# First-stage transposes in four banks of their own, statistics and normalization in a new order

## The edit

The sixteen transposes of a group are four units in a row, placed ahead of a projection that doesn't read them, and go to the four banks `ps_s` and `ps_p`, which the score matmuls use later; the first two score steps wait for the last of them to be read. The three side banks turn among the other units alone. ScalarE writes the high part first and then the scaled rows over their own PSUM bank, where VectorE reads them (the SBUF tile `h_full` is gone). The next group's statistics follow directly on a group's last low part on VectorE; reciprocal and offset are taken later (`group_factors`). ScalarE's normalization moves to `NORM_AFTER`, ahead of the weights' high parts, and the splits of the weights move to `HIGH_AT` and `LOW_AT`.

```diff
-BEFORE = [("T", 0, 0), ("T", 0, 1), ("T", 0, 2), ("T", 0, 3), ("G", 0, 0), ("G", 0, 1), ("GQ",),
-          ("T", 1, 0), ("T", 1, 1), ("Q", 0, 0), ("QT",), ("KT", 0), ("T", 1, 2), ("T", 1, 3), ("Q", 0, 1), ("G", 1, 0), ("G", 1, 1),
-          ("T", 2, 0), ("T", 2, 1), ("K", 0, 0), ("KT", 1), ("T", 2, 2), ("T", 2, 3), ("K", 0, 1), ("G", 2, 0), ("G", 2, 1),
-          ("T", 3, 0), ("T", 3, 1), ("K", 0, 2), ("KT", 2), ("T", 3, 2), ("T", 3, 3)]
-NORM_AFTER = {("T", k, 3): k + 1 for k in range(GROUPS - 1)}
+def group_turns(k):
+    return [("T", k, c) for c in range(HC)]
+
+BEFORE = (group_turns(0) + [("G", 0, 0), ("G", 0, 1), ("GQ",)] + group_turns(1) + [("Q", 0, 0), ("QT",), ("KT", 0), ("Q", 0, 1), ("G", 1, 0), ("G", 1, 1)]
+          + group_turns(2) + [("K", 0, 0), ("KT", 1), ("K", 0, 1), ("G", 2, 0), ("G", 2, 1)] + group_turns(3) + [("K", 0, 2), ("KT", 2)])
+
+NORM_AFTER = {("T", 0, 3): 1, ("KT", 0): 2, ("KT", 1): 3}
+STATS_AFTER = {("T", 0, 3): 1, ("T", 1, 3): 2, ("T", 2, 3): 3}
...
+SIDE_BANKS = 3
+RING = [u for u in SIDE if u[0] != "T"]
+SIDE_BANK = {u: n % SIDE_BANKS for n, u in enumerate(RING)}
+BANK_HELD_BY = {u: RING[n - SIDE_BANKS] for n, u in enumerate(RING) if n >= SIDE_BANKS}
+BANK_HELD_BY.update({("T", k, c): ("T", k - 1, c) for k in range(1, GROUPS) for c in range(HC)})
...
-SPLIT_BEFORE = {("T", 2, 3): ["V0"], ("T", 3, 3): ["K1"], ("G", 3, 1): ["Q1"]}
+HIGH_AT = {("T", 0, 3): "Q0", ("KT", 0): "K0", ("KT", 1): "V0", ("KT", 2): "K1", ("G", 3, 1): "Q1"}
+LOW_AT = {("Q", 0, 1): "K0", ("K", 0, 1): "V0", ("K", 0, 2): "K1", ("G", 3, 1): "Q1"}
...
         def bank(u):
-            return banks[NUMBER[u] % len(banks)]
+            return (ps_s + ps_p)[u[2]] if u[0] == "T" else banks[SIDE_BANK[u]]
...
                 for u in BEFORE:
-                    if u == ("T", 2, 3):
-                        pool.wait_ge(rstd_done, 2 * 4)
                     side(u)
-                    if u == ("T", 1, 3):
-                        pool.wait_ge(rstd_done, 2 * 3)
-                        w.low(pool, "K0")
...
-                        nc.scalar.activation(h_full[:, c % 2, :], bank(u)[:, :], ACT.Identity, bias=shift, scale=scale)
-                        nc.scalar.activation(hT(k)[0][:, c, :], bank(u)[:, :], ACT.Identity, bias=shift, scale=scale).then_inc(side_high, 1)
+                        nc.scalar.activation(hT(k)[0][:, c, :], bank(u)[:, :], ACT.Identity, bias=shift, scale=scale)
+                        nc.scalar.activation(bank(u)[:, :], bank(u)[:, :], ACT.Identity, bias=shift, scale=scale).then_inc(side_high, 1)
...
-                    for name in SPLIT_BEFORE.get(u, []):
-                        w.high(act, name, (side_done, last_use(name)))
+                    if u in NORM_AFTER:
+                        normalize(NORM_AFTER[u])
+                    if u in HIGH_AT:
+                        w.high(act, HIGH_AT[u], (side_done, last_use(HIGH_AT[u])) if HIGH_AT[u] not in ("Q0", "K0") else None)
...
                 def side(u, chunks=(0, 1, 2, 3)):
                     kind, n, out = u[0], NUMBER[u], bank(u)
-                    if n >= len(banks):
-                        pe.wait_ge(side_read, n - len(banks) + 1)
+                    if u in BANK_HELD_BY:
+                        pe.wait_ge(side_read, NUMBER[BANK_HELD_BY[u]] + 1)
...
+                    if i < 2:
+                        pe.wait_ge(side_read, NUMBER["T", GROUPS - 1, HC - 1] + 1)
...
-                            nc.vector.tensor_tensor(lo[:, c, :], h_full[:, c % 2, :], f32(hi[:, c, :]), ALU.subtract).then_inc(side_read, 1)
+                            nc.vector.tensor_tensor(lo[:, c, :], src[:, :], f32(hi[:, c, :]), ALU.subtract).then_inc(side_read, 1)
...
                 for u in BEFORE[HC - 1:]:
                     side(u)
+                    if u in STATS_AFTER:
+                        group_stats(STATS_AFTER[u])
                     if u in NORM_AFTER:
-                        group_stats(NORM_AFTER[u])
+                        group_factors(NORM_AFTER[u])
```

More of the change, by code:

```diff
@@ L214 @@
 NUMBER = {u: n for n, u in enumerate(SIDE)}
+SIDE_BANKS = 3
[3 more added lines that the diff above has]
+BANK_HELD_BY.update({("T", k, c): ("T", k - 1, c) for k in range(1, GROUPS) for c in range(HC)})
 ROPED = [u for u in SIDE if u[0] in ("Q", "K", "G", "GQ")]
 HIGHED = [u for u in SIDE if u[0] in ("T", "G", "V", "KT", "QT", "TK", "TQ")]
-TURNED = [u for u in SIDE if u[0] == "T"]
 def weight_of(u):
@@ L317, in stage_attention @@
             vg = sb("vg", [P, SLOTS, 2, 2 * D], F32R, first)
-            h_full = sb("h_full", [P, 2, GT * P], F32, first)
             kg_tok = sb("kg_tok", [P, GT, P], F32, first)
@@ L360, in stage_attention @@
         ffn_hi, ffn_lo = [ffn_parts[:, i * HC * OWN * P:(i + 1) * HC * OWN * P].rearrange("p (c n) -> p c n", c=HC) for i in range(2)]
-        banks = [(hold if i == NUMBER[AFTER[-1]] % 3 else keep).enter_context(nc.psum_tensor(f"side{i}", [P, 512], F32)) for i in range(3)]
-        last_sums = banks[NUMBER[AFTER[-1]] % len(banks)]
+        last_bank = SIDE_BANK[AFTER[-1]]
+        banks = {i: (hold if i == last_bank else keep).enter_context(nc.psum_tensor(f"side{i}", [P, 512], F32))
+                 for i in (last_bank, *(i for i in range(SIDE_BANKS) if i != last_bank))}
+        last_sums = banks[last_bank]
         ps_s = [keep.enter_context(nc.psum_tensor(f"ps_s{i}", [P, 512], F32)) for i in range(2)]
@@ L394, in hT @@
             return (hT0_hi, hT0_lo) if k == 0 else (hTg_hi, hTg_lo)
-        g_rows = h_full[:, 0, 0:OWN * P]
+        g_rows = turn[:, 0, 0, 0:OWN * P]
         def g_width(qt, ch):
@@ L502, in side @@
                         nc.gpsimd.tensor_tensor(out, t1[:, 0:n], t2[:, 0:n], ALU.add).then_inc(rope_done, 1)
-                    for name in SPLIT_BEFORE.get(u, []):
-                        w.low(pool, name)
+                    if u in LOW_AT:
+                        w.low(pool, LOW_AT[u])
                 pool.memset(eps[:, :], EPS).then_inc(eps_ready, 1)
@@ L577, in side @@
                         _, k, c = u
-                        t = TURNED.index(u)
                         if k == 0:
                             act.wait_ge(scale_ready, c + 1)
-                        if t >= 2:
-                            act.wait_ge(side_read, NUMBER[TURNED[t - 2]] + 1)
                         if k >= 2:
@@ L626, in _ @@
                         w.high(act, "G", halves=(u[2] - 1,))
[L627 to L632, removed]
                 def g_exponent(hd, qt, ch):
@@ L1042, in group_stats, with group_factors @@
                     joined(k, GT - 1)
+                def group_factors(k):
                     dve.wait_ge(std_done, k + 1)
@@ L1155, in _ @@
                 group_stats(0)
+                group_factors(0)
                 dve.wait_ge(rstd_done, 2)
```

## What the kernel has to compute

```python
mod = (silu(c) @ wmod).reshape(1, 6, 1, -1)
sa, ca, ga, sb, cb, gb = ...                      # six rows of 512; the gates ga, gb are kept away from zero
h = layernorm(x) * (1 + ca) + sa                  # x: 1 x 2048 x 512
q, k, v = h @ Wq.T, h @ Wk.T, h @ Wv.T            # 32 heads of 64
q, k = rope(q), rope(k)
# heads 0-29: blocks of 256 queries, keys from 128 ahead of the block, causal; heads 30, 31: all keys, causal
x = x + ga * (attention(q, k, v) @ Wo.T + bo)
h = layernorm(x) * (1 + cb) + sb
g = silu(h @ w_gate) * (h @ w_up)                 # 512 -> 2048; of every four the two largest by size are kept
x = x + gb * (keep_two_of_four(g) @ w_down)
```

## The kernel as it stood

| | |
|---|---|
| median of 3 runs | 375.29 us (373.44 to 376.69) |
| the profiled execution | 373.54 us, span of its slowest core 371.7 us |
| TensorE matmul busy | 324.0 us (87%) |
| VectorE busy | 281.9 us (76%) |
| ScalarE busy | 231.6 us (62%) |
| GpSimd busy | 132.0 us (36%) |
| matmul busy, 50 to 60 us / 60 to 70 us | 6.91 us / 9.49 us |
| granted TensorE clock there | 0.78 / 0.88 |
| matmul busy, 70 to 80 us / 80 to 90 us | 7.06 us / 9.47 us |
| granted TensorE clock there | 0.80 / 0.86 |

### One profiled run, no edit

How to read it: one execution, slowest core, us unless ns; L and a number is a source line. 1 busy time by engine, 2 the same in 40 slices (tenths; PEclk the granted TensorE clock), 3 DMA queues, 4 the chain that set the end, 5 groups by cost and what they waited for, 6 DMA issues and landing times. The chain is left out here.

```text
span 371.7 us, 5838 instructions; the slowest of 8 cores (368.0 to 371.7 us)
## 1 busy us (share of the span) xinstructions
PE 324.0 (87%) x1883; PEld 266.6 (72%) x1883; DVE 281.9 (76%) x741; ACT 231.6 (62%) x470; POOL 132.0 (36%) x85
## 2 busy tenths in 40 slices
PE   0429978979889989999999999999989689899995
PEld 0329676857657968888888888888867568678883
DVE  1863564645766789988997799988987778898984
ACT  3455773726389676787587968889758354763420
POOL 0046263446500018757256433845658000000000
PEclk9999996969999999999999999999999999999999
DMA  7999273030300083280207333333332129535001
GB/s 177 301 307 313 71 210 115 0 113 2 114 2 0 2 272 131 82 276 14 78 3 196 116 115 99 128 115 115 115 113 60 55 74 287 220 118 209 0 0 56
DMA packets 12125, 44.34 MB, mean 119 GB/s; under 512 B 1088, under 2 KB 4160, under 8 KB 8640
## 3 DMA queue, kind: packets, MB, share of 16 engines
q1 hardware_dynamic: 10944, 39.78, 33.4%
q10 hardware_dynamic: 1152, 4.19, 3.6%
HBM read 43.45 MB, written 0.52 MB: 118 GB/s over the span
## 5 line engine op out<-in xcount | busy, mean ns | idle before, releaser
L135 POOL TENSOR_TENSOR w_lo<-w_raw,w_hi 128x1024 fp32r<-128x1024 f32 (+1 forms) x36 | 81.4, 2282 | 48.3 <-ACT w_hi L123 31.2
L793 PE MATMUL side<-w_hi,hT_hi 128*128 128x512 f32 (+3 forms) x152 | 42.9, 408 | 12.1 <-DVE hT_lo L1139 7.6
L712 ACT ACTIVATE prob<-prob,negmax 128x256 f32<-128x256 f32 (+1 forms) x60 | 33.4, 561 | 14.2 <-DVE negmax L1228 14.2
L123 ACT ACTIVATE w_hi<-w_raw 128x1024 fp32r<-128x1024 f32 (+1 forms) x40 | 38.5, 1010 | 5.8 <-DMA w_raw<-wq 5.8
L793 PE MATMUL side<-w_lo,hT_hi 128*128 128x512 f32 (+3 forms) x152 | 39.5, 385 | 0.0
L793 PE MATMUL side<-w_hi,hT_lo 128*128 128x512 f32 (+3 forms) x152 | 39.4, 384 | 0.0
L793 PEld LDWEIGHTS side<-w_hi,hT_hi 128*128 128x128 f32 x152 | 26.8, 207 | 17.3 <-DVE hT_lo L1139 8.0
L502 POOL TENSOR_TENSOR k_tok<-rope_parts 128x512 f32<-128x512 f32 (+1 forms) x12 | 15.1, 1259 | 63.6 <-DVE rope_parts L1058 63.6
L1228 DVE CUSTOM_DVE_ANT_0 prob<-ps_s,mask_sb 128x256 f32<-128x256 f32 (+1 forms) x60 | 26.9, 487 | 10.5 <-PE ps_s L927 10.5
L793 PEld LDWEIGHTS side<-w_lo,hT_hi 128*128 128x128 f32 x152 | 29.1, 205 | 4.8
L793 PEld LDWEIGHTS side<-w_hi,hT_lo 128*128 128x128 f32 x152 | 29.0, 204 | 4.8
(11 more groups left out here) (234 smaller groups left out, 836.2 us busy)
## 6 DMA issues: line engine op xcount, KB each, us to landing
xg<-x_groups SPq DMA_DIRECT2D x16, 256.0 KB, 9.1
w_raw<-wo SPq DMA_DIRECT2D x4, 1024.0 KB, 5.0
w_raw<-wq SPq DMA_DIRECT2D x3, 1024.0 KB, 5.8
w_raw<-wk SPq DMA_DIRECT2D x3, 1024.0 KB, 9.2
w_raw<-wv SPq DMA_DIRECT2D x3, 1024.0 KB, 5.8
w_late_raw<-wd SPq DMA_DIRECT2D x3, 1024.0 KB, 6.4
w_mod<-wmod SPq DMA_DIRECT2D x4, 512.0 KB, 9.3
rope_sb<-wmod ACTq DMA_DIRECT2D x4, 512.0 KB, 6.6
```

What stands on the lines that cost most here:

```text
L123: self.nc.scalar.activation(self.parts(u)[0][:, part, 0:n], raw[:, part, 0:n], ACT.Copy).then_inc(self.hi_done, 1)
L135: self.nc.gpsimd.tensor_tensor(self.parts(u)[1][:, part, 0:n], self.raw_place(u)[0][:, part, 0:n], f32(self.parts(u)[0][:, part, 0:n]), AL ...
L712: nc.scalar.activation(row, row, ACT.Exp, bias=negmax[:, c:c + 1], scale=-1.0, accum_out=den[:, c:c + 1]).then_inc(exped, 1)
L793: last = nc.tensor.matmul(out, left[a][:, c, left_cols], right[b][:, c, right_cols], start=(k == 0), stop=(k == 3 * n_chunks - 1))
```

## On the chip

The edit saved 0.58% of the run time.

The kernel after takes 372.84 us, the kernel before 375.13 us (medians of 20 runs each). The ratio is 0.9942, with a 95% interval of 0.9917 to 0.9966, so some 2.2 us faster.

The account below looks back on a forecast made before the run. The prediction took TensorE to set the first stage's pace, let down by buffers: 11 us won, less 4.6, 2.4 and 1.7, leaves 2.3 us, kept to the end. It gave 372.6 us, between 369.0 and 376.2 us.

Parts of the forecast that it names:

- its two large terms: For the first stage: about 11 us won by the transposes' own banks, and 4.6, 2.4 and 1.7 us put back.
- the two waits of the third group of rows and the two of the fourth: TensorE's waits of 1.20 and 1.73 us per group for VectorE's rope products, in shared side banks; claimed to go.
- this wins 11 us: First stage: both gaps, about 3 us each, and some 2.5 us each of half clock go, about 11 us.
- the two gaps: TensorE's bank waits in the third group and one group later, about 3 us each, claimed to go.
- the first gap: New TensorE gap of 4.6 us ahead of the second query projection, for the bank the first projection's rope frees.
- the next group: One group after the first new gap, the same order on VectorE was to hold TensorE 1.7 us.
- the clock falls in the first gap: Granted clock expected to fall in the new gap ahead of the second query projection, for 2.4 us more.
- these put 8.7 us back: First stage: new gap of 4.6 us, its clock fall of 2.4, and 1.7 us one group later.
- the gain is kept to the end: After the first stage the order is as before, so its gain was taken as kept.
- The strongest way to a slower kernel: Clock also falls in the second new gap and weights' high parts come late: 2.5 and 2 us, ending near 377 us.
- the second gap: New TensorE wait one group after the first, 1.7 us; a clock fall there was feared to cost 2.5 us.
- The weight arriving late: ScalarE, with normalization now ahead of the weights' high parts, delivers these late; feared to cost 2 us.

## Looking back

### Why the forecast time was right, and its two large terms were not

The main cause of the measured 2.2 us: in the old order the four banks of the transposes are worth about 6 us, and the new order of the work gives some 4 us of it back. The largest part of this is one new wait of 4.6 to 5.5 us, ahead of the second query projection, for a bank that VectorE frees only behind the statistics. With the banks alone, in the old order, the kernel took 368.95 us (ratio to before 0.9841, 0.980 to 0.9881), against 372.84 us for the whole change (0.9942) and 1.0031 for the new order without the banks. From the first projection to the first score matmul the median core takes 59.2 us before, 52.2 with the banks alone, 56.8 after. With the statistics moved behind the rope and nothing else changed (the rope-first kernel) it takes 54.3, so this order explains 2.5 of the 4.6 us. That kernel has two single times without an interval, 368.76 and 368.71 us, as long as the banks alone.

- That the banks end the two waits of the third group of rows and the two of the fourth (1.20 and 1.73 us each time) was right: none of them is left after.
- That this wins 11 us, two gaps of 3 us and two stretches at half clock of 2.5 us, was too much: the banks alone shorten the stretch by 7.0 us. Of these, waits are 3.3 (8.2 to 4.9), where about 6 were forecast for the two gaps. With the bank free, the key projection still waits 1.16 us for its weight's low part, and the fourth group's key transposes 1.66 us for GpSimd's sum of the rope. The clock's share was read on the slowest core, where each fall lasted longest: before, the third group's fell on six of the eight cores and the fourth's on five, at 1.3 to 2.4 us each. By the medians this is 1.4 us in the projections (19.7 to 18.3), not 5. What the forecast left out is 1.6 us in the transposes of rows: with a wait after every four or so they took 7.3 us in all, and in groups of about eight, with fewer waits between, 5.7.
- That the first projection's rope, now behind the low parts and the statistics, holds the next projection's bank, was right in place, and for the first gap in size: 4.6 us were forecast, 4.88 us measured on core 0. In the next group it was 2.50 us instead of 1.7. With the rope put ahead of the statistics, and nothing else changed, the first became 2.2 to 2.8 us, the second went, and the stretch became 2.5 us shorter. That the clock falls in the first gap came true as well, on all eight cores.
- That these put 8.7 us back was too much again: after is 4.6 us behind the banks alone (56.8 - 52.2). The new waits are 7.4 us on core 0 (6.3 by the forecast), but the sum of waits rises by only 4.2 at the median (4.9 to 9.1): all other waits together, among them those for the weight and for the key transposes, shrink to 1.7 us. And the fallen clock costs 1.4 us instead of 2.4 on core 0, where the projection after the gap takes 4.28 us (46.58 to 50.86) against 2.88 at full clock (58.64 to 61.52), and 1.3 to 2.0 us over the cores.
- So 11 less 8.7 gave 2.3 us, and 7.0 less 4.6 gave 2.4. The forecast of 372.6 us met the measured 372.84 because two terms were oversized by nearly as much, not because each was known. What the whole change moves in sums: waits up by 0.9 us, the rows' transposes down by 1.8, the Q, K and V projections down by 0.5, the other transposes by 0.3, and the global projections by 0.4, nearly all of it in their first block, which varies by more than that from core to core in each kernel. The step that failed is the same in both terms: a wait was priced at its full length and at the worst core's clock, without asking which wait stands next behind it.
- That the gain is kept to the end held: 282.9 us follow the stretch on core 0 before, and 283.0 after; the medians of the cores are 284.4 and 283.2.
- The strongest way to a slower kernel, the clock falling in the second gap too, came true on three cores. On 1, 6 and 7 the projection behind the first gap took 4.8 to 4.9 us (the others 4.2 to 4.35), and the global projection behind the second took 7.2 to 7.3 us (the others 5.8), 1.5 us more, where 2.5 were feared. Their stretch is 58.2 to 58.6 us against 56.3 to 56.9, though 1 us of this lies in the first block of global projections, ahead of both gaps. They are the three with the longest spans (368.3 to 370.8 us, the others 364.3 to 366.2); on cores 1 and 6 some 3 us of that arise behind the stretch. The weight arriving late, feared at 2 us, cost 0.2 to 0.4 us.

The Trainium skill describes both the clock and the order on VectorE. Its page "TensorE: Matmul & The Clock Gate", section "A second HAM failure mode: psum-queue depth-cycling", tells of a kernel that cycles through PSUM banks, idles briefly between groups of matmuls, and pays for it by a clock that goes up and down. This case agrees: with the three shared banks the granted clock falls to 0.50 after the waits and the projections of the stretch take 19.7 us; with the transposes' own banks it stays at 1.00 there and they take 18.3. Its page "PSUM — Partial Sum Buffer", section "Engine vs sequencer instructions", says that VectorE's queue is strictly first in, first out. This agrees as well: on core 6 the projection was done by 42.3 us, and its rope ran at 47.03, behind the statistics.

Left open: how the 2.1 us between the rope-first kernel (54.3 us) and the banks alone (52.2 us) divide between the splits, the normalization and the list. Over the whole kernel these two cannot be told apart (368.76 and 368.71 us beside 368.95), so what the rest of the new order costs there is open too. Taking the weight's split ahead as well won about 1 us of the stretch and nothing that the whole time shows. The in-place scaling in PSUM was not tried by itself; its pairs of passes follow each other 0.67 us apart as before.

### What to carry to other kernels

When buffers are added to let one engine run ahead, leave the order of the work as it is at first, and time that alone: here it was worth 6 us, and the reordering that came with it took back 4. In an engine that works strictly in order, whatever frees a buffer that another engine needs next (here 1.35 us of rope) belongs ahead of longer work that is needed later (2.8 us of statistics). And a wait is worth not its length but the distance to the next wait behind it: here two gaps that were counted at 6 us gave 3.3 us of waiting back.

### What the runs showed of the hardware

- Waits of the same length cost the clock on one core and not on another. In the rope-first kernel the projection after a wait of 2.0 us for the weight ran its four matmuls in 2.04 us on core 5 of one execution, and in 1.17 us on core 1 of another, after 1.99 us. In the kernel after, the wait of the third group's end is 2.50 us on cores 0 and 1; the global projection behind it takes 5.8 us on core 0 and 7.3 us on core 1.
- A granted clock of 0.50 can begin inside a long idle stretch: on core 6 after, the window of 46 to 48 us has no matmul and a clock of 0.51. There the low clock costs nothing until the first matmul at 48.42; the projection that begins then takes 4.90 us (48.42 to 53.32) instead of 2.88.
- Transposes take longer when they are cut up: a group of four ahead of a wait is busy 0.66 us, while sixteen in a row take 1.7 us to the start of the next matmul (37.49 to 39.18 on core 6), 0.42 us for four. In a row their records overlap, and ahead of a wait the last one is counted to its end, so part of what this adds could as well be called wait. So TensorE waits longer after than before (9.1 against 8.2 us) and is still through sooner. The row-transposes of the stretch take 7.3 us with shared banks, 5.5 to 5.7 with their own.
